# Third attention layer: floor by an int32 write, one ScalarE pass dropped, eight PSUM copies moved from VectorE to ScalarE

**Profiler page.** The page is one execution under the profiler, slowest core; times in us unless marked ns, Lnnn a source line. Parts: engine busy times, 40 slices in busy tenths (PEclk is TensorE's granted clock), DMA queues, the critical chain, the costliest instruction groups (busy, mean ns, idle before and its releaser), DMA issues. The chain is left out here.

```text
span 1358.7 us, 18577 instructions
## 1 busy us (share of the span) xinstructions
PE 894.4 (66%) x6838; PEld 592.0 (44%) x6840; DVE 854.7 (63%) x1896; ACT 499.8 (37%) x1064; POOL 166.0 (12%) x198
## 2 busy tenths in 40 slices
PE   3775786793667766465657767867648576755547
PEld 1233355572255344364433443745435452444435
DVE  6874545726643769977478635646455456798775
ACT  1642131151412248754335312121414131786532
POOL 0441001020420000000106200010114100000010
PEclk7895896985786888555779658978859768965558
DMA  6000000000000000000000000000000000000000
GB/s 209 1 1 0 1 1 1 1 2 1 0 1 1 1 1 0 1 0 1 1 6 0 1 1 0 1 1 2 2 1 0 1 0 1 0 1 1 1 0 6
DMA packets 3004, 8.59 MB, mean 6 GB/s; under 512 B 1593, under 2 KB 1593, under 8 KB 2721
## 3 DMA queue, kind: packets, MB, share of 16 engines
q1 hardware_dynamic: 2914, 7.41, 1.8%
HBM read 7.08 MB, written 0.34 MB: 5 GB/s over the span
## 5 line engine op out<-in xcount | busy, mean ns | idle before, releaser
L457 PE MATMUL banks<-p_embed,xn 82*64 82x82 f32 x112 | 21.1, 344 | 126.6 <-DVE xn L425 126.6
L2406 PE MATMUL banks<-attn_diag,attn_e 82*82 82x82 f32 x512 | 66.8, 309 | 41.1 <-DVE attn_z L2648 22.3
L2406 PEld LDWEIGHTS banks<-attn_diag,attn_e 82*82 82x82 f32 x512 | 61.3, 220 | 54.2 <-issue 31.8
L2420 PE MATMUL banks<-attn_frac,attn_vals 82*64 82x82 f32 x512 | 42.5, 349 | 59.0 <-DVE attn_frac L2683 59.0
L437 POOL TENSOR_TENSOR ffn_sums<-ffn_sums,neg_half 82x4 f32<-82x4 f32 x28 | 27.7, 1005 | 425.9 <-DVE ffn_sums L422 425.9
L1651 ACT ACTIVATE ffn_probs<-banks 82x984 f32<-82x984 f32 x40 | 37.3, 982 | 100.9 <-PE banks L1540 100.9
L457 PEld LDWEIGHTS banks<-p_embed,xn 82*64 82x64 f32 x112 | 12.7, 159 | 133.5 <-DVE xn L425 133.5
L537 POOL TENSOR_TENSOR mamba_drive<-mamba_spread_b,mamba_dtx 128x328 f32<-128x328 f32 x64 | 57.2, 901 | 70.4 <-DVE mamba_dtx L761 36.2
L2420 PEld LDWEIGHTS banks<-attn_frac,attn_vals 82*64 82x64 f32 x512 | 35.9, 225 | 66.4 <-DVE attn_frac L2683 33.2
L825 DVE TENSOR_TENSOR_SCAN mamba_state<-banks,mamba_drive 128x328 f32<-128x328 f32 x64 | 53.4, 834 | 14.3 <-issue 7.2
L1583 DVE TENSOR_REDUCE ffn_maxima<-banks 82x4 f32<-82x328 f32 x80 | 47.9, 660 | 13.7 <-PE banks L1551 13.7
(11 more groups left out here) (433 smaller groups left out, 2417.1 us busy)
## 6 DMA issues: line engine op xcount, KB each, us to landing
p_rest<-p_rest_dram SPq DMA_DIRECT2D x1, 2474.0 KB
low<-p_low_rest_dram SPq DMA_DIRECT2D x1, 1524.5 KB
patches<-p_patches_dram SPq DMA_DIRECT2D x3, 288.0 KB, 3.8
p_pairs<-p_pairs_dram SPq DMA_DIRECT2D x1, 514.0 KB
p_scan<-p_scan_dram SPq DMA_DIRECT2D x1, 419.5 KB
p_narrow_rest<-p_narrow_rest_dram SPq DMA_DIRECT2D x1, 381.0 KB
h<-p_text_dram SPq DMA_DIRECT2D x2, 164.0 KB
out_dram<-h SPq DMA_DIRECT2D x4, 82.0 KB
```

The source lines that it names most:

```text
L457: last = pe.transpose(w.psum[bank][0:f, u * TP:(u + 1) * TP], src[:, u, :], w.ident[0:TP, 0:TP])
L2406: last = pe.matmul(ps[4 + par][0:TP, (2 * c + t) * TP:(2 * c + t + 1) * TP], e[:, i, par, c, t * TP:(t + 1) * TP], diag[:, j % 2, 2 * par ...
L2420: last = pe.matmul(ps[6 + tile % 2][par * D:(par + 1) * D, 0:TP], vals[:, 2 * (tile // 2) + t, hd * D:(hd + 1) * D], frac[:, j % STEPS, pa ...
```

**Old kernel.**

| what | us |
|---|---|
| runs before | 1359.35, 1360.59 (median), 1365.64 |
| profiled execution, its own time | 1360.61 |
| its span, first to last instruction | 1358.7 |
| DVE busy, whole span | 854.7 (63%) |
| ACT busy, whole span | 499.8 (37%) |
| PE busy, whole span | 894.4 (66%) |

**Reference program.**

```
def qrt_damping(x):
    return jnp.sin(C1 * x) * jnp.exp(-(x * x) / PHI) + jnp.cos(C2 * x)

def ttt_filter(scores):
    int_scores = (jnp.abs(scores) * 1618.0).astype(jnp.int32)
    mod9 = int_scores % 9
    chaos = (mod9 == 0) | (mod9 == 3) | (mod9 == 6)
    return scores * jnp.where(chaos, 1.0 / PHI, 1.0)

scores = ttt_filter(q k^T / 8)            # 8 heads of 64
attn = softmax(scores)
attn = attn * qrt_damping(attn)
out = concat(attn v) @ Wo + bo
```

**Patch.** For every step, `size` scales by 1618/3 at once and `thirds` is gone, with its semaphore and its constant. `floor` subtracts 0.5, takes the larger of that and 0, and writes to `low`, which is now int32, so that the write rounds to a whole number. `keep` adds 1/3 and compares with `mag`; it reads and writes int32, and `filtering` reads int32. The layer norm's scratch moves from `low` to `mag`. For steps 0 to 7 `copy_scaled` leaves DVE's queue and stands in ACT's, behind `size(t+1)` and ahead of `keys` or `values`, as a Copy activation; steps 8 to 15 keep the copy on DVE.

```
-        mag, low = sb("mag", [TP, 2] + step), sb("low", [TP, 2] + step)
-        squares = low[:, 0, :, :, :]...
+        mag, low = sb("mag", [TP, 2] + step), sb("low", [TP, 2] + step, I32)
+        squares = mag[:, 0, :, :, :]...
...
 pool: pool.memset(half_pi[:, :], HALF_PI).then_inc(const_ready, 1)
-      pool.wait_ge(const_ready, 1)
-      pool.memset(minus_half[:, :], -0.5).then_inc(const_ready, 1)
-      pool.wait_ge(const_ready, 2)
...
 act:  def size(j):
...
-          act.activation(mag[...], scores_of(j), ACT.Abs, scale=1618.0).then_inc(mag_ready, 1)
-      def thirds(j):
-          act.wait_ge(mag_ready, j + 1)
-          act.activation(flat(mag, j % 2), flat(mag, j % 2), ACT.Identity, scale=1.0 / 3.0,
-                         bias=minus_half[:, 0:1]).then_inc(third_ready, 1)
+          act.activation(mag[...], scores_of(j), ACT.Abs, scale=1618.0 / 3.0).then_inc(mag_ready, 1)
+      def copy_scaled(j):
+          act.wait_ge(z_ps, j + 1)
+          act.activation(z[:, j, :, :, :].rearrange("p a c n -> p a (c n)"), w.banks[0:TP, 4:6, 0:4 * TP],
+                         ACT.Copy).then_inc(z_ready, 1)
...
           size(0)
-          thirds(0)
           for t in range(STEPS + 5):
...
               if t + 1 < STEPS + 5:
                   size(t + 1)
-                  thirds(t + 1)
+              if 3 <= t < STEPS + 3:
+                  copy_scaled(t - 3)
...
 dve:  def floor(j):
-          dve.wait_ge(third_ready, j + 1)
-          dve.tensor_scalar(low, mag, MAGIC, -MAGIC, ALU.add, ALU.add)
+          dve.wait_ge(mag_ready, j + 1)
+          dve.tensor_scalar(low, mag, -0.5, 0.0, ALU.add, ALU.max)
       def keep(j):
-          ... scalar=1.0 / 6.0, in1=mag, op0=ALU.subtract, op1=ALU.is_le
+          ... scalar=1.0 / 3.0, in1=mag, op0=ALU.add, op1=ALU.is_le
...
           for t in range(STEPS + 4):
...
               peaks(t)
-              if 3 <= t < STEPS + 3:
-                  copy_scaled(t - 3)
               if t >= 4:
                   rest(t - 4)
```

More of the change, by code:

```diff
@@ L2324, in attn3 @@
         step = [2, 2, SEQ]
-        mag, low = sb("mag", [TP, 2] + step), sb("low", [TP, 2] + step)
-        squares = low[:, 0, :, :, :].rearrange("p a c n -> p (a c n)")[:, 0:NT * D].rearrange("p (i n) -> p i n", n=D)
+        mag, low = sb("mag", [TP, 2] + step), sb("low", [TP, 2] + step, I32)
+        squares = mag[:, 0, :, :, :].rearrange("p a c n -> p (a c n)")[:, 0:NT * D].rearrange("p (i n) -> p i n", n=D)
         e, z, frac, damp = (sb(n, [TP, STEPS] + step) for n in ("e", "z", "frac", "damp"))
@@ L2330, in attn3 @@
         peak, total = sb("peak", [TP, STEPS, 4]), sb("total", [TP, STEPS, 4])
-        half_pi, minus_half = (sb(n, [TP, 1]) for n in ("half_pi", "minus_half"))
+        half_pi = sb("half_pi", [TP, 1])
         oT = kf[:, 0, 0:2, :].rearrange("p c (i n) -> p (c i) n", n=TP)
@@ L2336, in attn3 @@
             "const_ready", "q_ps", "q_ready", "k_ps", "k_ready", "v_ps", "v_ready")
-        s_ps, mag_ready, third_ready, floor_ready, kept_ready, filtered, peak_ready = sem(
-            "s_ps", "mag_ready", "third_ready", "floor_ready", "kept_ready", "filtered", "peak_ready")
+        s_ps, mag_ready, floor_ready, kept_ready, filtered, peak_ready = sem(
+            "s_ps", "mag_ready", "floor_ready", "kept_ready", "filtered", "peak_ready")
         exp_ready, recip_ready, diag_ready, z_ps, z_ready, turns_ready, rest_ready, square_ready, damp_ready = sem(
@@ L2497, in _ @@
                 keys(i)
-            act.wait_ge(const_ready, 2)
+            act.wait_ge(const_ready, 1)
             def size(j):
@@ L2503, in size @@
                     act.wait_ge(kept_ready, j - 1)
-                act.activation(mag[:, j % 2, :, :, :], scores_of(j), ACT.Abs, scale=1618.0).then_inc(mag_ready, 1)
-            def thirds(j):
-                act.wait_ge(mag_ready, j + 1)
-                act.activation(flat(mag, j % 2), flat(mag, j % 2), ACT.Identity, scale=1.0 / 3.0,
-                               bias=minus_half[:, 0:1]).then_inc(third_ready, 1)
+                act.activation(mag[:, j % 2, :, :, :], scores_of(j), ACT.Abs, scale=1618.0 / 3.0).then_inc(mag_ready, 1)
+            def copy_scaled(j):
+                act.wait_ge(z_ps, j + 1)
+                act.activation(z[:, j, :, :, :].rearrange("p a c n -> p a (c n)"), w.banks[0:TP, 4:6, 0:4 * TP], ACT.Copy
+                               ).then_inc(z_ready, 1)
             def square(j):
@@ L2571, in _ @@
                     size(STEPS + 5 + i // 2)
-                    thirds(STEPS + 5 + i // 2)
                 cosines(i)
@@ L2609, in floor @@
             def floor(j):
-                dve.wait_ge(third_ready, j + 1)
-                dve.tensor_scalar(flat(low, j % 2), flat(mag, j % 2), MAGIC, -MAGIC, ALU.add, ALU.add).then_inc(floor_ready, 1)
+                dve.wait_ge(mag_ready, j + 1)
+                dve.tensor_scalar(flat(low, j % 2), flat(mag, j % 2), -0.5, 0.0, ALU.add, ALU.max).then_inc(floor_ready, 1)
             def keep(j):
                 dve.wait_ge(floor_ready, j + 1)
-                dve.scalar_tensor_tensor(out=flat(low, j % 2), in0=flat(low, j % 2), scalar=1.0 / 6.0, in1=flat(mag, j % 2),
-                                         op0=ALU.subtract, op1=ALU.is_le).then_inc(kept_ready, 1)
+                dve.scalar_tensor_tensor(out=flat(low, j % 2), in0=flat(low, j % 2), scalar=1.0 / 3.0, in1=flat(mag, j % 2),
+                                         op0=ALU.add, op1=ALU.is_le).then_inc(kept_ready, 1)
             def filtering(j):
@@ L2645, in copy_scaled @@
                 dve.wait_ge(z_ps, j + 1)
-                if j >= STEPS:
-                    dve.wait_ge(a_ready, j - STEPS + 1)
+                dve.wait_ge(a_ready, j - STEPS + 1)
                 dve.tensor_copy(z[:, j % STEPS, :, :, :].rearrange("p a c n -> p a (c n)"), w.banks[0:TP, 4:6, 0:4 * TP]
```

**Estimate beforehand.** DVE was taken to bound stretch A (busy 54.42 of 55 us), ACT close behind, with ACT's tail setting its end. `product(0)` 5.2 us earlier a pass, 10.4 in all, from 1360.6 gave 1350.2 us; range 1343 to 1356.

**Effect.** Faster: a run takes 0.51% less time than it did.

The changed kernel takes 1355.11 us (median of 13 runs, 1350.78 to 1360.74) against 1361.69 for the kernel before (13 runs, 1359.35 to 1366.25). The ratio is 0.9949, 95% interval 0.9931 to 0.9967: faster by 6.6 us, where 10.4 were forecast. At 0.5% the gain is small, but the interval leaves out 1. The profiled execution's own time is 1354.89, with a span of 1352.9.

A forecast was written before the change was run, and what follows sets the result against it.

The forecast's parts named there:

- one of the prediction's own signs of being wrong: Wrong if DVE has no wait before `product(0)`, `size(5)` still waits, or any int32 row exceeds its fp32 time.
- Item 1: Layer's start: `floor(0)` no longer waits for `thirds(0)`; it and DVE work up to `peaks(3)` start 0.87 us earlier.
- Both int32 rivals: Filter: `floor` alone 0.34 us slower, 1355.0 us, chance 0.14; all three filter operations slower, 1396.8 us, chance 0.05.
- the upper bound for the copy, 0.84: ACT's copy could take 0.84 us instead of 0.71, costing 0.13 for each on the path, seven a pass.
- Item 2: Head: waits of `turn_scaled(1)` (2.74 us) and `size(5)` (1.24) go; `exponentials(4)` at 515.49, 2.5 us earlier.
- Item 3: Steps 5 to 7: bound by ACT, 5.09 us each; `exponentials(7)` at 530.76 instead of 534.18.
- Item 4: Tail: copy 5 ends at 533.73, `turn_scaled(6)` at 533.77 instead of 537.90, slow at 2.43 us; `size(10)` at 537.65.
- Item 5: Tail: `size`, copy, turn and scores form a loop of 5.23 us per step; `size(11)` at 542.88, DVE waits.
- Item 6: Tail's end: `size(11)` to `product(0)` 7.29 us instead of 8.49; `product(0)` at 550.17, gain 5.2 us a pass.
- The rival of copies that come late: ACT copies late, loop also in steps 4 to 7, or PE slows earlier: gain 0 to 3 a pass, chance 0.08.
- The rival that the clock holds in the tail: PE still at 2.4 GHz at `turn_scaled(6)`: `product(0)` at 546.71, gain 8.7 us a pass, 1343.3 us, chance 0.15.
- VectorE's unused relief: Before `product(0)`: DVE alone would be ready at 546.25, so some 4 us of its relief are not used.

The follow-up runs named there:

- Experiment 6: Changed kernel plus constant matmuls on TensorE at the layer's head, 6 behind step 0 and 2 behind step 1: 1355.76 us, ratio 0.9944.
- experiment 9: Changed kernel plus three constant matmuls on TensorE in the 0.81 us idle time before the third L1084 group of the last layer: 1350.59 us, ratio 0.9914.
- Experiments 3: Changed kernel with the copy ahead of `size(t+1)` in ScalarE's queue instead of behind it: 1342.8 us, ratio 0.9882.
- Experiment 4: Changed kernel plus constant matmuls on TensorE, 12 ahead of `turn_scaled(6)` and 4 ahead of `turn_scaled(7)`: 1348.66 us, ratio 0.9929.
- experiment 2: Kernel before with only the first half's copies moved to ScalarE, `thirds` and the fp32 `floor` kept: 1367.23 us, ratio 1.0063.
- experiments 9 and 10: Three constant matmuls in the last layer's idle time, added to the changed kernel (1350.59 us) and to that kernel with the copy ahead of `size` (1348.16 us).

**Why the prediction was right, and where it was off.**

The direction, the mechanism inside the layer and the range held. That the range held is in part luck: 1355.1 lies in 1343 to 1356 only at its far end, which was set by the price of a slower int32 `floor` that did not arise; what brought the time there, the last layer, had no term at all. And one of the prediction's own signs of being wrong came true: `size(5)` still waits. By the prediction's own items:

- **Item 1** held: `floor(0)` at 497.41 - 0.41 = 497.00 (forecast 497.05), `exponentials(3)` at 511.43 - 0.41 = 511.02 (511.04).
- **Costs of the parts.** Eight copies of 0.83 us left DVE, copies on ACT take 0.70 to 0.74 (0.713 on average) with slots of about 0.60, `thirds` is gone, and no int32 row is above its fp32 time. Both int32 rivals (a chance of 0.14 and 0.05) are out by the groups of DVE, and the point of the upper bound for the copy, 0.84, did not arise.
- **Item 2 failed.** "This wait goes" was wrong: `size(4)` waits 0.36 and `size(5)` 0.24. The working took 1.37 for the turn and 0.80 for the scores, the durations at full clock; around `turn_scaled(0)` PE ran at 1.2 GHz. `exponentials(4)` start at 516.41 - 0.41 = 516.00 and not 515.49. Experiment 6, with the head held at 2.4 GHz, gives 0.45 of these 0.51 us back. In the first pass of experiment 9 the clock stays up at the head without any constants there, and `size(4)` and `size(5)` do not wait either; the layer is only 0.2 us shorter, since the 16 projections at its start take 6.21 us and not 5.94.
- **Item 3** held: steps of 5.10 with no idle time. `exponentials(7)` come at 531.68 - 0.41 = 531.27 in place of 530.76, which is item 2's delay and nothing more.
- **Item 4** held in kind: a slow turn, 2.50 us. `turn_scaled(6)` comes at 534.41 in place of 533.77, 0.13 more than item 2's delay: copy 5 lasts 0.74 and not 0.71, and the turn starts 0.14 behind its end (533.94 + 0.74 = 534.68, then 534.82) where the sum had 0.04, for which it names no row. The trace of before shows 0.14 there as well, from DVE's copy (536.93 + 0.83 = 537.76) to the turn at 537.90.
- **Item 5** held in kind and nearly in size: the loop is 5.34 long, not 5.23, by the same hand-over (539.32 + 0.70 = 540.02, then the turn at 540.17). Experiments 3 and 4 each open it, by the copy's place or by the clock, and the layer falls by 3.1 and 3.4 us.
- **Item 6**: from `size(11)` to `product(0)` 551.40 - 544.05 = 7.35, not 7.29.

The sum of the misses: 0.51 + 0.13 + 0.11 + 0.06, with 0.01 in rounding, is 0.82 us a pass, so 4.4 instead of 5.2, or 8.7 instead of 10.4 in two passes. The mechanism was right; these terms of the sum were mis-sized.

The rival of copies that come late (a chance of 0.08) names as one of its conditions that PE falls to 1.2 GHz earlier. That happened at `turn_scaled(0)`, but the loop did not form in steps 5 to 7, and it took 0.5 us a pass and not the 2.2 to 5.2 that this rival had.

The larger part of the miss is a sentence that failed: "A shift of `product(0)` reaches the end of the kernel whole." It reaches the end of the layer whole (4.37 and 4.32 by the layer's length), but the last layer gives 5.1 us back, through PE's clock. Experiment 9 shows that cause in its profiled execution. The prediction's only entry for the clock was the tail of stretch A.

The rival that the clock holds in the tail did not come about by itself. Experiment 4 brought it about by hand: the prediction's 546.71 for `product(0)` became 547.98 - 0.42 = 547.56 (its layer starts at 483.01), of whose 0.85 us more 0.5 is item 2's miss.

VectorE's unused relief, "some 4 us", is found where item 5 put it: 1.98 us of waiting before `product(0)`, and 0.91 and 1.13 us before the floors behind the two late `size`, 4.0 in all.

**What to carry to other kernels.**

Moving an operation to an engine that has a free slot is not enough: look at what stands in front of it in that engine's queue and who waits for its result. Here the same copy two lines earlier was worth 3 us a pass. When two engines are close, price both halves of an exchange alone: one of them may cost (3.7 to 3.8 us a pass here) unless the other has made room first.

A span is not a sum of layers' own gains. Compare the length of each layer in both traces before looking for the miss inside the changed one.

**What the runs showed of the hardware that was not expected.**

TensorE's clock can fall in unchanged code far behind the change. In the last layer it fell behind an idle time of 0.81 us that the trace of experiment 2 also has, there without a fall. What differs ahead of it is when the clock rose in the burst of L1074, first of before, then of after:

```profile
1325.57 11.69 PE L1074 MATMUL banks<-xT,low 128*128 128x328 f32 x32
```

```profile
1314.69 10.52 PE L1074 MATMUL banks<-xT,low 128*128 128x328 f32 x32
```

That burst lasts 10.5 to 10.9 us in the seven profiles that fell later (the clock rises early, so more of it runs at 2.4 GHz), and 11.4 to 11.7 in the three that did not. In experiments 9 and 10 it is short as well (10.53 and 10.60 us), and with the idle time filled the clock stays up. The third attention layer's head shows the same pairing. Ten of the twelve profiles have no constants there, 20 passes in all. In 15 of these the first 16 projections (L2383 in after) take 5.80 to 5.97 us, and each time the clock has fallen by the end of the second group of four projections behind them; in the other 5 they take 6.21 or 6.22 us, and the clock does not fall there. The Trainium skill ("TensorE: Matmul & The Clock Gate", Part 1) has the first slow matmuls differ between runs of one kernel. The head agrees: the two passes of experiment 9 differ there (6.21 and 5.93 us) though their code is the same. In the last layer the two profiles of the changed kernel agree, and the difference lies between kernels. Why the early rise goes with a fall later was not settled; that filling the idle time goes with no fall is seen in both profiles that have it (experiments 9 and 10).

ScalarE's records grow in a back-to-back queue while their spacing does not: the exponentials last 0.42 us at 516.41, 0.43 at 521.50 and 0.45 at 526.60, yet steps stay 5.09 to 5.10 apart. A mean duration can rise with no cost in time; slots tell what was paid.
